# Gathered rows by halves, weights by member pairs, wide down products: one feed-forward kernel rebuilt

## The chip, the cores and the metric

The kernel runs on one core of a Trainium2 chip. The metric is the device time of one execution in microseconds (us), the lower the better. Beside it stands one profiled execution, whose trace gives the start and the length of each instruction on the engines: TensorE (PE for its products, PEld for its weight loads), VectorE (DVE), ScalarE (ACT), GpSimd (POOL) and SyncE (SP).

## The reference

Per batch element a 32x32 matrix is picked from a table by an index, x is mixed with it, and the result goes through a gated feed-forward layer whose hidden values are thinned: of each four neighbours only the two of largest size are kept.

```python
w = weights[conditions]                        # 32 indices into a table of 200 x 32 x 32
y = jnp.einsum('bct,bcd->bdt', x, w)           # x: 32 x 32 x 256, f32
h = silu(einsum('bsh,hi->bsi', y, w_gate)) * einsum('bsh,hi->bsi', y, w_up)   # 256 -> 1024
# of each 4 neighbours along i the 2 of largest abs stay, the others become 0
out = x + einsum('bsi,ih->bsh', h_sparse, w_down)                              # 1024 -> 256
```

All of it is f32. Where TensorE multiplies in its faster f32r form, an operand is split into a high part (rounded to f32r) and a low part (what is left), and three products (high x high, high x low, low x high) are summed.

## The kernel before

The 1024 rows (32 batch elements x 32) are two halves of 512 columns, the 1024 hidden values two parts q of 512, each part four members j of 128. So there are four units (half, q) of four members, 16 pairs of a gate and an up product. A pair is 12 f32r products of 512 columns (`split_product`, L444): three terms, two slices k of the contracted 256, gate and up. They go through a ring of three pairs of PSUM banks; pair n waits for `h_done` of pair n-3.

- **Start.** SP loads the 32 indices (`cond_sb`, L167), POOL gathers 32 table rows of 4 KB into 32 partitions (L185), DVE transposes them (`diagonal`, L280) and, with ACT, copies the blocks into a block-diagonal `mix_diag` (L284, L210). TensorE runs 15 products on a zeroed tile `warm` (L427) meanwhile, then mixes half 0 with 8 f32 products (L438), which the trace shows as 16 instructions, since an f32 product is two. High and low parts of y and of the weights come from ACT and DVE (L201, L290, L205, L297); the weights are read with a stride of four elements, because members are interleaved in memory. `first_gates` (L464) then starts the pairs 0 and 1.
- **Middle.** For each pair ACT makes silu (L216) and the absolute value (L223), DVE the product h (L303), and for each unit DVE compares, sums, tallies and masks (L311 to L351).
- **Down.** `down(g, q)` (L478) makes 128 rows x 256 outputs. For q = 0 the masked h is split by ACT (L231) and DVE (L363), and 12 f32r products of 256 columns follow (L493). For q = 1 four plain f32 products of 256 columns (8 instructions, L496) use h and the raw weights. Two groups are put between the pairs (`DOWN_AFTER`), the rest follows pair 15. DVE adds x (L368), SP stores, eight times.

Each engine has its own program inside a `Block`: it branches into it at the start, and all engines meet at the end of it. Two lines set the order that matters below:

```python
DOWN_AFTER = {10: [(0, 0)], 12: [(1, 0)], 15: [(0, 1), (1, 1)]}
sp.wait_ge(gather_sent, 1)      # SP and ACT send the rest of the weights when POOL has issued the gather
```

Of the kernel before, what the change touches and what calls it, by code (L numbers as in the profile page):

```python
# [5 lines left out]
def adaln_ffn(nc: bass.Bass, x: bass.AP, cond: bass.AP, cond_w: bass.AP, w_gate: bass.AP,  # L27
              w_up: bass.AP, w_down: bass.AP, out: bass.AP):
# [3 lines left out]
    i32 = mybir.dt.int32  # L32
# [3 lines left out]
    P = 128  # L36
    B, C, T = x.shape
    S, _, D = cond_w.shape
    I = w_gate.shape[1]
    NB = P // C  # L40
    NG = B // NB
    KT = T // P
    M = 4
    NQ = I // (M * P)
    NH = 2
    TH = B * D // NH
    GH = NG // NH
# [3 lines left out]
    WARM_START = 15  # L51
    LAST = len(UNITS) - 1


    SPLIT = [0, 2]
# [6 lines left out]
    x_v = x.rearrange("(g b) c t -> (b c) g t", b=NB)  # L62
    out_v = out.rearrange("(g b) c t -> (b c) g t", b=NB)
    gate_v = w_gate.rearrange("(k p) (q n) -> p k q n", p=P, q=NQ)
    up_v = w_up.rearrange("(k p) (q n) -> p k q n", p=P, q=NQ)
    down_v = w_down.rearrange("(q p j) h -> p q (j h)", q=NQ, j=M)
    table_v = cond_w.rearrange("s c d -> s (c d)")

    ctx = ExitStack()
    with ctx:  # L70
# [3 lines left out]
        def sem(name):  # L74
# [3 lines left out]
        cond_sb = sb("cond_sb", [B, 1], i32)  # L78
# [3 lines left out]
        down_hl = sb("down_hl", [P, 2, M * T], f32r)  # L82
        h_hl = sb("h_hl", [P, len(SPLIT), 2, M, TH], f32r)
        y_hl = sb("y_hl", [P, 2, NH, KT, TH], f32r)
        warm = sb("warm", [P, TH], bf16)
        silu = sb("silu", [P, 3, TH], f32)
        h = sb("h", [P, len(UNITS), M, TH], f32)
        a = sb("a", [P, 2, M, TH], f32)

        mix_row = h[0:B, 1, 0:2].rearrange("b m t -> b (m t)")  # L90
        mix_c = h[0:C, 1, 2:4].rearrange("c m t -> c (m t)").rearrange("c (d b) -> c d b", b=B)
        mix_diag = a[:, 1, 0:2].rearrange("p m t -> p (m t)").rearrange(
            "p (g b d) -> p g b d", g=NG, b=NB)
        far = sb("far", [P, 4, TH], bf16)
# [4 lines left out]
        ring = [ctx.enter_context(nc.psum_tensor(f"bank{i}", [P, TH], f32)) for i in range(2 * RING)]  # L99
        y_banks = ctx.enter_context(nc.psum_tensor("y_banks", [P, KT, TH], f32))  # L100
# [3 lines left out]
        w_in = [[sem(f"gate_in{q}") for q in range(NQ)], [sem(f"up_in{q}") for q in range(NQ)]]  # L104
        first_in = sem("first_in")
        down_in = sem("down_in")
        gather_sent = sem("gather_sent")
        mix_in = sem("mix_in")
        zero_done = sem("zero_done")
        transposed = sem("transposed")  # L110
        diag_done = sem("diag_done")
        diag_last_done = sem("diag_last_done")
# [14 lines left out]
        down_lo = sem("down_lo")  # L127
        h_hi = sem("h_hi")
        h_lo = sem("h_lo")
        warm_zero = sem("warm_zero")  # L130
        table_loaded = sem("table_loaded")
        stored = sem("stored")

        block = ctx.enter_context(nc.Block())

        def gate_bank(n):
            return ring[2 * (n % RING)]

        def up_bank(n):
            return ring[2 * (n % RING) + 1]  # L140

        def down_bank(g):

            return y_banks[:, g, 0:T] if g < 2 else ring[2 * ((PAIRS - RING + g // 2 - 1) % RING) + g % 2][:, 0:T]

# [3 lines left out]
        def diagonal_block(b):  # L149

            return mix_diag[b * C:(b + 1) * C, :, b, :], mix_c[:, :, b::NB].rearrange("c d g -> c g d")

        PIECES = [(0, w, k, k + 1) for w in range(2) for k in range(KT)] + \
                 [(q, w, 0, KT) for q in range(1, NQ) for w in range(2)]

        def pieces_until(q, w, k):
            return 1 + max(i for i, piece in enumerate(PIECES) if piece[:2] == (q, w) and piece[2] <= k)

# [388 lines left out]
```

## Time and profile before

| | us |
|---|---|
| median of 3 runs | 87.04 (87.0 to 87.06) |
| the profiled execution | 87.0 |
| its span, first to last instruction | 85.2 |
| PE busy / PEld busy | 78.5 / 64.7 |
| DVE busy / ACT busy / POOL busy | 65.9 / 35.2 / 2.6 |

The span leaves out 1.8 us of the execution, before its first and after its last instruction. Busy time says how long an engine had something in hand, not what the program waited for. A product's record is longer than the distance to the next one, as products overlap; what a product costs in a row of them is the distance of two starts. The same holds, by some 0.1 us, for DVE and ACT.

### The profile page before, as it was taken

The numbers are of one execution on the slowest core, as the hardware profiler recorded it, in microseconds if no ns is written. First come the engines' busy times: TensorE is split into PE (matmuls) and PEld (weight loads), VectorE is DVE, ScalarE is ACT, GpSimd is POOL, SyncE is SP. The second block draws the span as 40 slices with busy tenths as digits, with TensorE's granted clock in tenths as the row PEclk, the third lists the DMA queues.
The fourth block names the chain that finished last, engine by engine and source line by source line (L and its number), as shares of the span: only waits on it lengthen the run. The fifth ranks groups of instructions, "written<-read, shape, count | busy, mean of one in ns | idle before, by whom it ended". The sixth has DMA issues, their size and how long they took to land.

```text
span 85.2 us, 1047 instructions
## 1 busy us (share of the span) xinstructions
PE 78.5 (92%) x399; PEld 64.7 (76%) x399; DVE 65.9 (77%) x84; ACT 35.2 (41%) x49; POOL 2.6 (3%) x7
## 2 busy tenths in 40 slices
PE   3990899999999999999999999999999999999970
PEld 1330887898888786888898888888899999998850
DVE  0039979695379799999999999899999999950150
ACT  0194789944675255279632505225583000000000
POOL 7400000000000000000000000000000000000000
PEclk9999999999999999999999999999999999999999
DMA  1989997000000000000000000000000000043033
GB/s 13 342 226 401 358 395 296 0 8 0 0 0 0 0 0 0 0 0 0 0 0 0 12 0 0 0 4 0 0 0 0 0 8 0 0 144 102 0 123 123
DMA packets 3685, 5.44 MB, mean 64 GB/s; under 512 B 320, under 2 KB 2368, under 8 KB 3680
## 3 DMA queue, kind: packets, MB, share of 16 engines
q1 hardware_dynamic: 2816, 4.20, 14.1%
q10 hardware_dynamic: 816, 1.05, 3.6%
q0 software_dynamic: 48, 0.13, 0.5%
q8 instruction: 3, 0.05, 0.2%
q14 instruction: 2, 0.02, 0.1%
HBM read 4.33 MB, written 1.05 MB: 63 GB/s over the span
## 4 chain that ended last, share of the span: by engine, by line
PE 61%; DVE 18%; ACT 11%; DMA 4%; POOL 2%; issue 1%; POOLq 0%; DVEq 0%
PE bank L453 29%; PE bank L496 12%; PE bank L493 10%; PE y_banks L496 4%; DVE h L303 4%; DMA h<-in_L_cond_weights,cond_sb 4%; PE y_banks L493 3%; DVE far L325 3%; ACT up_hl L201 2%; PE y_banks L438 2%; DVE up_hl L290 2%; ACT gate_hl L201 2%; DVE h L280 2%; DVE gate_hl L290 2%; ACT a L223 2%; ACT y_hl L205 2%
## 5 line engine op out<-in xcount | busy, mean ns | idle before, releaser
L453 PE MATMUL bank<-y_hl,up_hl 128*128 128x512 f32 x96 | 24.4, 390 | 0.0
L453 PE MATMUL bank<-y_hl,gate_hl 128*128 128x512 f32 x84 | 21.7, 394 | 0.1
L453 PEld LDWEIGHTS bank<-y_hl,up_hl 128*128 128x128 f32 x96 | 17.9, 188 | 4.0 <-DVE up_hl L290 0.3
L453 PEld LDWEIGHTS bank<-y_hl,gate_hl 128*128 128x128 f32 x84 | 15.4, 188 | 3.9 <-DVE h L303 0.9
L223 ACT ACTIVATE a<-h 128x512 f32<-128x512 f32 x16 | 10.0, 627 | 11.5 <-DVE h L303 11.5
L216 ACT ACTIVATE silu<-bank 128x512 f32<-128x512 f32 x16 | 9.3, 588 | 9.3 <-PE bank L453 9.3
L303 DVE TENSOR_TENSOR h<-bank,silu 128x512 f32<-128x512 f32 x16 | 11.0, 685 | 1.6 <-ACT silu L216 1.5
L496 PE MATMUL bank<-down_raw,h 128*128 128x256 f32 x48 | 10.9, 379 | 0.0
L351 DVE SCALAR_TENSOR_TENSOR h<-count,h 128x512 f32<-128x512 bf16 x16 | 10.2, 685 | 0.1
L496 PEld LDWEIGHTS bank<-down_raw,h 128*128 128x128 f32 x48 | 8.9, 190 | 1.1
L493 PE MATMUL bank<-down_hl,h_hl 128*128 128x256 f32 x72 | 9.7, 290 | 0.0
L493 PEld LDWEIGHTS bank<-down_hl,h_hl 128*128 128x128 f32 x72 | 9.0, 191 | 0.2
L368 DVE TENSOR_TENSOR x_sb<-bank,x_sb 128x256 f32<-128x256 f32 x6 | 2.4, 420 | 5.8 <-PE bank L496 5.8
L311 DVE TENSOR_TENSOR far<-a 128x2048 bf16<-128x2048 f32 x3 | 6.8, 2282 | 0.0
L438 PE MATMUL y_banks<-a,x_sb 128*128 128x128 f32 x32 | 4.0, 277 | 2.7 <-DVE a L284 2.7
L280 DVE STREAM_TRANSPOSE h<-h 32x1024 f32<-32x1024 f32 x1 | 1.9, 1927 | 5.7 <-DMA h<-in_L_cond_weights,cond_sb 5.7
L438 PEld LDWEIGHTS y_banks<-a,x_sb 128*128 128x128 f32 x32 | 3.8, 192 | 3.3 <-issue 3.2
L427 PE MATMUL bank<-warm 128*128 128x512 bf16 x15 | 4.9, 495 | 1.3 <-POOL warm L182 1.3
L231 ACT ACTIVATE h_hl<-h 128x1024 fp32r<-128x1024 f32 x4 | 4.2, 1058 | 2.5 <-DVE h L351 2.5
L290 DVE TENSOR_TENSOR gate_hl<-gate_raw,gate_hl 128x512 fp32r<-128x512 f32 (+1 forms) x3 | 4.1, 1404 | 0.9 <-ACT gate_hl L201 0.9
L363 DVE TENSOR_TENSOR h_hl<-h,h_hl 128x1024 fp32r<-128x1024 f32 x4 | 4.8, 1217 | 0.0
L427 PEld LDWEIGHTS bank<-warm 128*128 128x128 bf16 x15 | 1.7, 121 | 4.0 <-issue 2.0
(33 smaller groups left out, 63.2 us busy)
## 6 DMA issues: line engine op xcount, KB each, us to landing
up_raw<-in_L_ffn_w_up SPq DMA_DIRECT2D x2, 512.0 KB, 5.7
down_raw<-in_L_ffn_w_down SPq DMA_DIRECT2D x1, 1024.0 KB, 9.2
out<-x_sb SPq DMA_DIRECT2D x8, 128.0 KB, 1.7
x_sb<-in_x ACTq DMA_DIRECT2D x1, 512.0 KB, 3.5
gate_raw<-in_L_ffn_w_gate ACTq DMA_DIRECT2D x2, 256.0 KB, 4.2
gate_raw<-in_L_ffn_w_gate SPq DMA_DIRECT2D x1, 512.0 KB, 5.8
x_sb<-in_x SPq DMA_DIRECT2D x1, 512.0 KB, 7.5
cond_sb<-in_itok_B SPq DMA_DIRECT2D x1, 0.1 KB, 1.6
```

The costliest lines, as they stand in the source:

```text
L216: nc.scalar.activation(silu[:, n % 3], gate_bank(n)[:], ACT.Silu).then_inc(silu_done, 1)
L223: nc.scalar.activation(a[:, u % 2, j], h[:, u, j], ACT.Abs).then_inc(abs_done, 1)
L290: nc.vector.tensor_tensor(w_hl[w][:, LO, q, k:end], raw_piece(q, w, k, end), w_hl[w][:, HI, q, k:end].bitcast(f32), ALU.subtract).then_inc ...
L303: nc.vector.tensor_tensor(h[:, u, j], up_bank(n)[:], silu[:, n % 3], ALU.mult).then_inc(h_done, 1)
L311: step(nc.vector.tensor_tensor(far.rearrange("p (i j) t -> p i j t", j=2), au[:, 0:2].unsqueeze(2).broadcast_to([P, 2, 2, TH]), au[:, 2:4] ...
L351: nc.vector.scalar_tensor_tensor(h[:, u, j], count[:, j], bound, h[:, u, j], op, ALU.mult).then_inc(masked, 1)
L363: nc.vector.tensor_tensor(h_hl[:, i, LO, j:j + 2], h[:, u, j:j + 2], h_hl[:, i, HI, j:j + 2].bitcast(f32), ALU.subtract).then_inc(h_lo, 1)
L427: nc.tensor.matmul(ring[0][:], warm[:, 0:P], warm[:], start=True, stop=True)
L438: last = nc.tensor.matmul(y_banks[:, k, i * P:(i + 1) * P], x_sb[:, g, k * P:(k + 1) * P], mix_diag[:, g].rearrange("p b d -> p (b d)"), s ...
L453: last = nc.tensor.matmul(dst, w_hl[w][:, s, q, k, j], y_hl[:, m, half, k], start=i == 0, stop=i == len(terms) - 1)
L493: last = nc.tensor.matmul(down_bank(g), hs[:, m, j, tokens], down_hl[:, s, cols], start=first and i_term == 0, stop=False)
L496: last = nc.tensor.matmul(down_bank(g), h[:, u, j, tokens], down_raw[:, q, cols], start=first, stop=end)
```

## The change

Arrays are laid out anew on the host, and most of the program is written again.

- **Start.** The table comes as 1600 rows of 512 B (eight pieces per entry). SP loads 128x4 numbers, DVE adds them to row numbers (`rows_sb`), POOL gathers 128 rows for each half. DVE transposes 128x128 instead of 32x1024. For half 0 and k = 0 TensorE multiplies straight from the transposed rows with 16 f32 products of 32 rows and 32 columns (`mixing_by_batch`), which take four row groups of the array in turn; for k = 1 four block-diagonal products follow. `mix_diag` is filled by DVE products with a 0/1 mask. The warm-up is 12 products on a constant that the program's prologue sets. All loads go through SP; all but the first three wait until the gather has landed.
- **Weights** come with the members in order, so ACT and DVE read them without a stride, gate first, two members at a time.
- **Down.** All four units are split. The down weights are the stationary operand, h moves with 512 columns: 12 products per unit and 128 outputs. No group stands between the pairs. The last unit's last two members, for the last 128 outputs, are cut into products of 256 columns. x is added from a transposed copy `x_t`, loaded anew; there are six outputs.
- **Low halves by DMA.** For units 0 and 1 and for the down weights, ACT writes the rounded negative into the low buffer, and a POOL DMA adds the f32 value onto it (`accum_op=ALU.add`): six transfers of 512 KB, which stand in the place of DVE subtractions. For units 2 and 3 DVE makes the low part.
- **Programs** of the engines are called one after the other, without a `Block`: no branch at the start, no meeting at the end.

```diff
-    DOWN_AFTER = {10: [(0, 0)], 12: [(1, 0)], 15: [(0, 1), (1, 1)]}
...
-        block = ctx.enter_context(nc.Block())
+        ones = nc.const_aps.tensor_like(1.0, banks[:, 0], bf16)
...
+        def sync_program(sp):
+            sp.dma_start(cond_sb[:], cond).then_inc(cond_in, 16)
+            sp.dma_start(x_sb[:, 0:GH, :], x[0]).then_inc(x_in[0], 16)
+            sp.dma_start(raw_w[0][:, 0, 0, 0:2 * P], w_gate[0, 0, 0]).then_inc(first_in[0], 16)
+            sp.wait_ge(mix_in[0], 16)
+            for k in range(1, KT):
+                sp.dma_start(raw_w[0][:, 0, k, 0:2 * P], w_gate[0, 0, k]).then_inc(first_in[k], 16)
...
+        def gpsimd_program(pool):
...
+            pool.wait_ge(rows_done, 1)
+            for half in range(NH):
+                nc.gpsimd.indirect_dma_start(
+                    out=mix_row[:, half], out_offset=None, in_=table,
+                    in_offset=bass.IndirectOffsetOnAxis(ap=rows_sb[:, half:half + 1], axis=0),
+                    engine_sem=gather_sent,
+                ).then_inc(mix_in[half], 16)
...
+            def low_h(u, j, end):
+                pool.wait_ge(h_neg, parts_until(u, j))
+                pool.dma_start(h_hl[:, u, LO, j:end], hs[u][:, j:end],
+                               accum_op=ALU.add).then_inc(h_lo_sent[u][j // 2], 16)
...
+            def negative_h(u, j, end):
+                act.wait_ge(masked, M * u + end)
+                nc.scalar.activation(h_hl[:, u, LO, j:end], hs[u][:, j:end], ACT.Copy,
+                                     scale=-1.0).then_inc(h_neg, 1)
...
+            gate_silu(14)
+            negative_h(1, 0, 2)
+            absolute(13)
+            negative_h(1, 2, 4)
+            gate_silu(15)
...
+            dve.wait_ge(cond_in, 16)
+            nc.vector.tensor_tensor(rows_sb[:], cond_sb[:, 0:NH], cond_sb[:, NH:2 * NH], ALU.add).then_inc(rows_done, 1)
+            transpose_rows(0)
...
+            def mixing_by_batch():
+                pe.wait_ge(transposed, 1)
+                pe.wait_ge(x_in[0], 16)
+                for g in range(GH):
+                    for b in range(NB):
+                        rows = slice(b * C, (b + 1) * C)
+                        last = nc.tensor.matmul(banks[:, b, g * D:(g + 1) * D], x_sb[rows, g, 0:P],
+                                                mix_w[rows, g, 0], start=True, stop=True)
...
+            def down(u, i, members=range(M)):
+                q = UNITS[u][1]
+                _, k, begin, end, bank = OUTPUTS[i]
...
+                for j in members:
+                    for m, s in ((HI, HI), (HI, LO), (LO, HI)):
...
+                        last = nc.tensor.matmul(bank[:, begin:end], down_hl[:, s, q, j, k * P:(k + 1) * P],
+                                                h_hl[:, u, m, j, begin:end],
+                                                start=(q, j, m, s) == first, stop=(q, j, m, s) == final)
...
+            for u in range(NQ):
+                for k in range(KT):
+                    down(u, k)
+            pe.wait_ge(h_done, ACC_PAIR + 1)
+            down(LAST - 1, 2)
+            down(LAST - 1, UNFINISHED)
+            down(LAST, 2)
+            down(LAST, UNFINISHED, range(HALVED[0]))
+            for i in range(UNFINISHED + 1, len(OUTPUTS)):
+                down(LAST, i, HALVED)
```

Three places of the order show it. First TensorE's start; before it stands so (`a` holds `mix_diag`, `diag_done` and `diag_last_done` say that it is filled):

```order
L427 MATMUL bank<-warm 128x512 [waits warm_zero]
L427 MATMUL bank<-warm 128x512 x14
L438 MATMUL y_banks<-a,x_sb 128x128 [waits diag_last_done,diag_done,x_in0]
L438 MATMUL y_banks<-a,x_sb 128x128 x7
L464 MATMUL bank<-y_hl,gate_hl 128x512 [waits y_hi,w_hi]
```

and now (`h` holds the transposed rows and `mix_diag`):

```order
L535 MATMUL banks<-const-bfloat16-1.0 128x512 [waits barrier_Pool_Activation_PE_DVE_SP_release]
L535 MATMUL banks<-const-bfloat16-1.0 128x512 x11
L544 MATMUL banks<-h,x_sb 128x32 [waits x_in0,transposed,w_hi]
L544 MATMUL banks<-h,x_sb 128x32 x15
L558 MATMUL banks<-h,x_sb 128x128 [waits diag_done,x_in0]
L558 MATMUL banks<-h,x_sb 128x128
L558 MATMUL banks<-h,x_sb 128x128 [waits diag_done]
L558 MATMUL banks<-h,x_sb 128x128
L585 MATMUL banks<-y_hl,gate_hl 128x512 [waits y_hi]
```

The first y no longer waits for the diagonal, and 16 small products stand where four of 128 columns stood.

Second GpSimd's program, before:

```order
L180 UNCONDITIONAL_BRANCH [waits barrier_Pool_Activation_PE_DVE_SP_gather]
L182 MEMSET warm 128x512
L183 MEMSET a 128x1024
L185 DMA h<-in_L_cond_weights,cond_sb 32x1024 [waits cond_in]
L70 UNCONDITIONAL_BRANCH
```

and now:

```order
L220 MEMSET own_block 128x4 [waits barrier_Pool_Activation_PE_DVE_SP_gather]
L223 MEMSET own_block 32x1 [waits blocks_marked]
L223 MEMSET own_block 32x1 x3
L226 DMA h<-in_table,rows_sb 128x128 [waits rows_done]
L226 DMA h<-in_table,rows_sb 128x128
L234 DMA down_hl<-down_raw 128x1024 [waits down_neg] x2
L239 DMA h_hl<-h 128x1024 [waits h_neg] x4
```

The gather now waits for a DVE instruction (`rows_done`), and six adding transfers have come behind the gathers.

Third TensorE behind the last pair, before (a stretch of it, of the f32 groups of q = 1 and the f32r groups of q = 0):

```order
L496 MATMUL y_banks<-down_raw,h 128x256 x3
L493 MATMUL bank2<-down_hl,h_hl 128x256 [waits h_lo,h_done]
L493 MATMUL bank2<-down_hl,h_hl 128x256 x11
L496 MATMUL bank2<-down_raw,h 128x256 [waits masked]
L496 MATMUL bank2<-down_raw,h 128x256 x3
```

and now (`h_lo_sent00` says that a low half has been added up by a POOL transfer):

```order
L573 MATMUL banks<-y_hl,up_hl 128x512 x6
L615 MATMUL banks<-h_hl,down_hl 128x512 [waits down_lo_sent0,h_hi,down_hi,y_lo]
L615 MATMUL banks<-h_hl,down_hl 128x512 [waits h_hi]
L615 MATMUL banks<-h_hl,down_hl 128x512 [waits h_lo_sent00]
L615 MATMUL banks<-h_hl,down_hl 128x512 [waits h_hi] x2
```

All down products are f32r with 512 columns now, and each waits for its own part of h, the low one for a transfer.

## Rows read from the trace of the kernel before

**Rows 1.** The page: busy us (share of the span) and instructions of each engine.

```profile
PE 78.5 (92%) x399; PEld 64.7 (76%) x399; DVE 65.9 (77%) x84; ACT 35.2 (41%) x49; POOL 2.6 (3%) x7
```

**Rows 2.** Stretches: length, busy PE, PEld, DVE, ACT, POOL (instructions), granted clock, DMA.

```profile
10.80:32.50 21.70, 21.59 (x102) 17.30 (x100) 16.69 (x19) 13.87 (x18) 0.00 (x0) 1.00 0.17 66
32.50:60.20 27.70, 27.69 (x133) 23.41 (x134) 27.26 (x36) 12.69 (x21) 0.00 (x0) 1.00 0.00 1
60.20:82.65 22.45, 22.44 (x137) 20.42 (x135) 16.58 (x25) 3.75 (x5) 0.00 (x0) 1.00 0.11 36
```

**Rows 3.** Timeline of TensorE's products: start, us, line, count.

```profile
16.60 1.95 PE L438 MATMUL y_banks<-a,x_sb 128*128 128x128 f32 x16
18.30 1.62 PE L453 MATMUL bank<-y_hl,gate_hl 128*128 128x512 f32 x6
...
42.16 1.52 PE L453 MATMUL bank<-y_hl,up_hl 128*128 128x512 f32 x6
43.52 1.60 PE L493 MATMUL y_banks<-down_hl,h_hl 128*128 128x256 f32 x12
44.95 1.55 PE L453 MATMUL bank<-y_hl,gate_hl 128*128 128x512 f32 x6
...
60.04 3.61 PE L496 MATMUL y_banks<-down_raw,h 128*128 128x256 f32 x16
```

**Rows 4.** Waits: waiter, releaser, us in total, times, longest.

```profile
PEld bank L453 <- DVE h L303: 0.9, 2, 0.5
```

**Rows 5.** Timeline of the end: the last DVE instruction.

```profile
82.67 0.42 DVE L368 TENSOR_TENSOR x_sb<-bank,x_sb 128x256 f32<-128x256 f32 x1 [0.44 <-PE bank L496]
```

**Rows 6.** Timeline of all engines from the start to the first gates.

```profile
0.75 0.39 SPq L167 DMA_DIRECT2D cond_sb<-in_itok_B  x1
...
2.61 0.96 POOL L185 DMA_INDIRECT h<-in_L_cond_weights,cond_sb  x1 [0.45 <-DMA cond_sb<-in_itok_B]
...
5.68 1.93 DVE L280 STREAM_TRANSPOSE h<-h 32x1024 f32<-32x1024 f32 x1 [5.68 <-DMA h<-in_L_cond_weights,cond_sb]
...
8.91 2.02 PE L438 MATMUL y_banks<-a,x_sb 128*128 128x128 f32 x16 [2.72 <-DVE a L284]
...
10.82 3.02 PE L464 MATMUL bank<-y_hl,gate_hl 128*128 128x512 f32 x12
```

**Rows 7.** The mixing line: count, duration ns min/median/max, first and last start.

```profile
L438 PEld LDWEIGHTS y_banks<-a,x_sb x32: 186/192/192, 8.9 to 18.2; 128*128 128x128 f32 x32
```

**Rows 8.** Groups of ACT: busy us, mean ns of one, idle before.

```profile
L216 ACT ACTIVATE silu<-bank 128x512 f32<-128x512 f32 x16 | 9.3, 588 | 9.3 <-PE bank L453 9.3
...
L231 ACT ACTIVATE h_hl<-h 128x1024 fp32r<-128x1024 f32 x4 | 4.2, 1058 | 2.5 <-DVE h L351 2.5
```

**Rows 9.** DMA issues of 512 KB: queue, KB, median us to landing.

```profile
x_sb<-in_x ACTq DMA_DIRECT2D x1, 512.0 KB, 3.5
...
x_sb<-in_x SPq DMA_DIRECT2D x1, 512.0 KB, 7.5
```

**Rows 10.** Timeline of DVE between pairs, two times two neighbours.

```profile
27.50 1.22 DVE L325 TENSOR_TENSOR far<-a 128x1024 bf16<-128x1024 f32 x1
28.64 0.69 DVE L303 TENSOR_TENSOR h<-bank,silu 128x512 f32<-128x512 f32 x1
...
46.63 0.68 DVE L333 TENSOR_TENSOR sums<-far 128x1024 bf16<-128x1024 bf16 x1
47.24 0.68 DVE L303 TENSOR_TENSOR h<-bank,silu 128x512 f32<-128x512 f32 x1
```

**Rows 11.** Line 70, the end of the block: ns min/median/max, first to last start.

```profile
L70 SPq COMPARE_BRANCH  x1: 33/33/33, 84.8 to 84.8; - x1
...
L70 PEldq EVENT_SEMAPHORE  x1: 51/51/51, 85.2 to 85.2; - x1
```

**Rows 12.** Timeline of the warm-up: some of TensorE's weight loads.

```profile
1.73 0.15 PEld L427 LDWEIGHTS bank<-warm 128*128 128x128 bf16 x1 [0.28 <-issue]
...
4.29 1.41 PEld L427 LDWEIGHTS bank<-warm 128*128 128x128 bf16 x7 [0.28 <-issue]
```

More of the change, by code:

```diff
@@ new lines, in scalar_program @@
+            for k in range(KT):
+                high_weights(k)
+                high_y(*Y_PIECES[k])
+            for i in range(KT, LATER):
+                high_weights(i)
+            act.wait_ge(table_loaded, 1)
+            gate_silu(0)
+            gate_silu(1)
+            absolute(0)
+            high_weights(LATER)
+            gate_silu(2)
+            absolute(1)
+            high_weights(LATER + 1)
+            high_y(*Y_PIECES[KT])
+            absolute(2)
+            gate_silu(3)
@@ new lines, in vector_program @@
+            compare(1, 2)
+            compare(1, 3)
+            sum_up(1)
+            product(8)
+            product(9)
+            tally(1)
+            mask(1, 0)
+            product(10)
+            mask(1, 1)
+            compare(2, 1)
+            product(11)
+            mask(1, 2)
+            mask(1, 3)
+            product(12)
+            compare(2, 2)
+            compare(2, 3)
+            product(13)
+            sum_up(2)
+            tally(2)
+            mask(2, 0)
+            compare(3, 1)
@@ L425, in warm_up, with tensor_program, mixing @@
+            for i in range(len(OUTPUTS)):
+                output(i)
+        def tensor_program(pe):
             def warm_up(times):
                 for _ in range(times):
-                    nc.tensor.matmul(ring[0][:], warm[:, 0:P], warm[:], start=True, stop=True)
-            def mixing(half):
+                    nc.tensor.matmul(gate_bank(0), ones[:, 0:P], ones, start=True, stop=True)
+            def mixing_by_batch():
+                pe.wait_ge(transposed, 1)
+                pe.wait_ge(x_in[0], 16)
+                for g in range(GH):
+                    for b in range(NB):
+                        rows = slice(b * C, (b + 1) * C)
+                        last = nc.tensor.matmul(banks[:, b, g * D:(g + 1) * D], x_sb[rows, g, 0:P],
+                                                mix_w[rows, g, 0], start=True, stop=True)
+                last.then_inc(mixed, 1)
+            def mixing(half, first=0):
@@ L432, in mixing @@
                     pe.wait_ge(y_lo, KT * half)
-                pe.wait_ge(diag_done, NB - 1)
-                pe.wait_ge(diag_last_done, 1)
-                for k in range(KT):
+                for k in range(first, KT):
                     for i in range(GH):
                         g = half * GH + i
+                        span = [groups.start <= g < groups.stop for groups in SPANS].index(True)
+                        if k == first and g == SPANS[span].start:
+                            pe.wait_ge(diag_done, span + 1)
                         last = nc.tensor.matmul(y_banks[:, k, i * P:(i + 1) * P],
@@ L474, in gate_up @@
                         continue
[L475 removed]
+                    last = split_product(dst, w, q, half, j)
                 last.then_inc(pair_done, 1)
[L478 to L498 removed]
@@ L514, in _ @@
[L514 to L529 removed]
+            pe.wait_ge(y_lo, len(Y_PIECES))
```

605 lines of the change are left out of this document (329 added, 276 removed).

## The prediction

> **What bounds the kernel now.** I read the page's engine table first: PE 92% busy, DVE 77%, ACT 41% [rows 1]. A busy PE alone proves little, so next the stretches: from the first gate product (10.8) to the last down product (82.65) PE has something in hand for 71.72 of 71.85 us [rows 2]. Third, the distances of starts in PE's timeline [rows 3]. Six f32r products of 512 columns take 43.52 - 42.16 = 1.36 us, 0.227 each; twelve of 256 columns take 44.95 - 43.52 = 1.43, 0.119 each; 16 mixing instructions take 18.30 - 16.60 = 1.70, 0.106 each. With these the stretch adds up. From 10.82 to 60.04 are 49.22 us; 192 gate and up products make 192 x 0.2267 = 43.5, the mixing of half 1 1.70, the two early down groups 2 x 1.43 = 2.86, together 48.1. So PE lost only 1.1 us there, 0.9 of it on `h_done` [rows 4]. From 60.04 to the last output's start at 82.67 all is down work [rows 3, 5]: 22.6, with the early groups 25.5. TensorE is the bound, and there are three places to gain: fewer PE us, an earlier first gate product, a shorter end.
>
> **The start.** In the trace [rows 6] the index load is issued at 0.75, POOL issues the gather at 2.61 (0.96 long), DVE starts on the rows at 5.68, mixing begins at 8.91 and the first gate at 10.82: 5.14 from rows to gate.
> - Until the rows. The change puts a DVE addition between index load and gather. The nearest row is the 256-column DVE output of 0.42 [rows 5]; at two columns it is less, bounds 0.1 and 0.7 with its two semaphores, I take 0.3. POOL now describes 128 rows for a half in place of 32. Bounds: nothing, or in proportion, 3 x 0.96 = 2.9. The transfer is half the bytes over four times the partitions, and I hold most of the 0.96 for fixed, so 0.3. Rows at 5.68 + 0.6 = 6.3.
> - Transpose: 1.93 us for 1024 elements a partition, 128 now: 0.25.
> - `mixing_by_batch`: 16 f32 products, 32 instructions, for which the trace has no row. Lower bound: 32 moving columns in place of 128, 0.106 / 4 = 27 ns, 0.9 us in all. Upper bound: the mixing row at 8.91, 2.02 / 16 = 126 ns, 4.0 us. The weight loads in it are 186 to 192 ns long at 106 to 126 apart [rows 7], so loads of 128 columns, not the moving ones, may set the pace, and the number of columns loaded stays. Against that four row groups take turns. I take 60 ns, the middle by ratio: 1.9 us.
> - The half's other slice, 8 instructions x 0.126: 1.0. It covers the ACT split of the first y (0.6 us, as the silu of equal size [rows 8]). With 0.2 for semaphores the first gate starts at 6.3 + 0.25 + 1.9 + 1.0 + 0.2 = 9.65, 1.15 earlier. Behind it SP sends the weights only when the rows have landed (6.3): the pieces of 128 to 256 KB land in the 3.5 us of the 512 KB row [rows 9] or less, by 9.8 to 11.5, and they are needed from 11.0 to 14 on. That is hidden; if the cover is gone, PE waits about 1 us.
>
> The Trainium skill, TensorE: Matmul & The Clock Gate, section LDWEIGHTS (loading the stationary operand), says that a load's time goes by its columns and that 32 rows take as long as 128. By its figure (columns / 1.2, 107 ns) 32 loads one after the other are an estimated 3.4 us and the sum below 82.6. The mixing row agrees on the columns; no row here has 32 rows.
>
> **Down products.** After the change: 90 of 512 columns x 0.2267 = 20.4, 12 of 256 x 0.119 = 1.4, together 21.8 against 25.5: 3.65 less. Two things make it: the f32 groups of q = 1 (64 instructions at about 0.21) become three f32r terms, and twelve of 512 cost 2.72 where two times twelve of 256 cost 2.86. All of it is on the path.
>
> **Covers that shrink.** No down group stands between pairs now, so DVE must keep PE's pace. A DVE step of 1024 bf16 columns costs 47.24 - 46.63 = 0.61, one of 512 f32 is as long (0.68 on record) and is taken at 0.60, one of 1024 f32 costs 28.64 - 27.50 = 1.14 [rows 10]. A unit has 4 products, 2 narrow and 2 wide compares, 4 sums and tallies, 4 masks: 14 x 0.60 + 2 x 1.14 = 10.7 us, against 4 x 2.72 = 10.9 on PE. That just fits; the stride that cost DVE time early is gone, so I leave 0.3 of the 1.1 us lost: 0.8 gained. The end: pair 15 is over at 9.65 + 43.5 + 1.7 + 0.2 = 55.0. From product 15 (some 56.8, as the last silu stands behind two ACT copies) DVE has 14 steps of 0.60 and 4 of 1.14, 13.0, and is through at 69.8. PE needs that last low part after 72 + 11 products, at 55.0 + 83 x 0.2267 = 73.8. So 4 us of slack.
>
> The low halves of unit 1 are the tightest. ACT's last two negations follow silu 14, which needs pair 14 (52.3): silu 0.59, negation 1.06, an absolute value of the silu's size 0.6, negation 1.06, the length of the ACT copy of 1024 columns [rows 8], so they are ready at 54.0 and 55.6. PE wants them after unit 0's 24 products, at 60.9 and 62.2: 6.9 and 6.6 us for 512 KB each, POOL's 1.2 for the issue included. Nearest rows: 3.5 us for a lone 512 KB load, 7.5 among others [rows 9]. That makes 4.7, no wait, or 8.7, a wait of 2.1. A transfer that reads both operands lies between; I take no wait and keep 2.1 for the range.
>
> **The end.** The last output is again 256 columns and 128 KB, so the last add to landing (82.67 to 84.8) stays. The meeting of the engines from 84.8 to 85.2 [rows 11] goes: 0.3, with 0.1 kept for SP's own end. The branch at the start is under 0.1 and counted at nothing.
>
> **The sum.** 1.15 + 3.65 + 0.8 + 0.3 = 5.9. The profiled execution took 87.0 (span 85.2, 1.8 around it), the median 87.04, so the two can be taken for each other: 87.0 - 5.9 = **81.1 us**.
>
> **The rivals.**
> - *The small products run one after the other* at the 126 ns of the mixing row: 4.0 in place of 1.9, 83.2. For it: the loads' length [rows 7]. Against: they stand in different row groups.
> - *The low halves come late*, as the 7.5 us load did: 2.1 more, 83.2. For it: two of them in a row on one queue, and DVE is busy 27.26 of 27.70 us between 32.5 and 60.2 [rows 2], so if POOL's issue had to wait for gaps of DVE it would find few. Against: no other traffic at that time. The Trainium skill, SBUF — State Buffer, section Who interferes with whom, says that a DVE instruction with two SBUF inputs contends with a GpSimd one that reads SBUF; by it the time would be this rival's, and no row here shows POOL beside a busy DVE.
> - *The gather pays for its 128 rows in proportion*: 2.6 more than taken, 83.7. The 0.96 us may be all rows or all fixed.
> - *The clock falls.* The granted clock reads 1.00 throughout [rows 2], yet the first seven warm-up loads start 0.427 apart and the last in 1.41 / 7 = 0.20 [rows 12]: 512 columns in 0.427 us are the 1.2 GHz level, for 3.0 us from the first product. After 2.7 us of idle PE it was still at the upper level at 8.91. Now the warm-up ends some 5.0 and the first wide product comes at 8.6, with small ones from 6.6. If it falls, another 3.0 us at half speed cost 1.5: 82.6.
> - *Slower than before.* The adding transfers are slow as such. They go one behind the other on one POOL queue, and PE can do nothing behind its wait but wait. The second low half of unit 1 must be there at 62.2; the gain of 5.9 is used up when it comes at 68.1, 12.5 us after its negation, some 5.5 us for each of the two transfers, about 95 GB/s. At 6.2 us each it comes 1.5 us later: 88.5. Unit 0's transfers would then also hold up the products 12 to 15, which reuse its buffer. For it: no row shows an adding transfer. Against: plain 512 KB landed in 3.5 us.
>
> **How the numbers follow.** Chances: forecast 0.50, small products in series 0.15, late low halves 0.13, gather 0.07, clock 0.07, slower 0.05, still faster (small products at their lower bound, no idle left: 79.5 and less) 0.03. The range: downwards 1.0 for the small products, 0.3 for the row addition and idle each, and 0.5 that several meet in part: 79.0. Upwards it takes in each single rival but the slow transfer, and half of a second: 84.2. Within 0.2% is about what a measurement of this kernel can't tell from no change. Faster by more: 0.94; same: 0.01; slower: 0.05.
>
> **What would show it.** First gate product near 9.65; mixing by batch 1.9 us long; pair 15 over near 55.0; PE without a gap of 0.3 us from there to the last down product near 76.9; waits on `h_lo_sent` absent; no barrier at the end. Wrong would be: a gap ahead of unit 1's down products (transfers), waits on `h_done` (DVE), a first gate behind 10.8 (gather or small products), 512-column products 0.427 apart (clock).

## The result and the profile after

The kernel went from 87.04 us (86.92 to 87.33, 8 executions) to 79.31 us (79.24 to 79.39, 8 executions; one more on record took 79.56): a ratio of 0.911, 95% interval 0.9099 to 0.912. The forecast was 81.1 in 79.0 to 84.2, so the direction and the range held, and the gain is 7.7 us where 5.9 were forecast. The profiled execution took 79.32, its span is 78.0, so 1.3 us lie outside the span where 1.8 did. Executions that ran over 1.5% longer than the fastest of the same program, at a lower granted clock, are left out of the times and ratios below; the profile of e_pool_add is of such an execution and is read for its clock and its start alone.

From the page, busy time by engine, GB/s in 40 slices of 1.95 us, and the chain that ended last:

```profile
PE 74.6 (96%) x362; PEld 59.7 (76%) x362; DVE 62.4 (80%) x92; ACT 42.1 (54%) x62; POOL 8.1 (10%) x17
...
GB/s 1 261 109 119 351 244 311 383 397 92 386 109 0 0 0 71 197 0 0 0 202 197 202 202 17 4 0 34 202 189 113 0 0 0 8 0 74 195 134 134
...
PE 96%; DVE 1%; issue 0%
```

TensorE lost 3.9 us of work against [rows 1] and went from 92 to 96% of a shorter span. The stretches show where it now works: the pairs, the down products, the start and the end (length, then busy time and instructions of PE, PEld, DVE, ACT and POOL, granted clock, DMA share, GB/s):

```profile
8.12:53.64 45.52, 45.52 (x211) 37.84 (x210) 40.65 (x58) 32.66 (x49) 4.24 (x5) 1.00 0.52 142
53.64:75.67 22.03, 21.99 (x103) 18.28 (x101) 19.53 (x29) 6.74 (x10) 1.02 (x2) 1.00 0.35 84
0.00:8.12 8.12, 7.05 (x52) 3.54 (x53) 1.82 (x6) 2.69 (x5) 2.88 (x11) 1.00 0.43 130
75.67:78.00 2.33, 0.00 (x0) 0.00 (x0) 0.42 (x1) 0.00 (x0) 0.00 (x0) 1.00 0.33 113
```

From the first gate product to the last down product PE has something in hand all the time. The waits of its products over the whole span are two, both ahead of the first gate, and no wait on a low half is among them; the 0.9 us that its weight loads waited on `h` [rows 4] are gone too:

```profile
PE banks L535 <- PEq L684: 0.8, 1, 0.8
PE banks L544 <- issue: 0.3, 1, 0.3
```

The start, from the timeline of all engines (the rows that answer to [rows 6]):

```profile
2.46 0.16 DVE L456 CUSTOM_DVE_ANT_0 rows_sb<-cond_sb 128x4 uint16<-128x4 uint16 x1 [2.46 <-DMA cond_sb<-in_cond]
2.92 1.20 POOL L226 DMA_INDIRECT h<-in_table,rows_sb  x1 [1.48 <-DVE rows_sb L456]
5.68 0.40 DVE L368 STREAM_TRANSPOSE h<-h 128x128 f32<-128x128 f32 x1 [3.06 <-DMA h<-in_table,rows_sb]
6.18 1.09 PE L544 MATMUL banks<-h,x_sb 32*128 32x32 f32 x32 [0.27 <-issue]
7.21 1.16 PE L558 MATMUL banks<-h,x_sb 128*128 128x128 f32 x8
8.12 0.47 PE L585 MATMUL banks<-y_hl,gate_hl 128*128 128x512 f32 x1
```

Rows still reach DVE at 5.68, as before, although the gather is issued 0.3 later and takes 0.24 longer to issue. The 32 small mixing instructions take 7.21 - 6.18 = 1.03 us, 32 ns each on average, and the first gate comes at 8.12 in place of 10.82. By their starts in the trace they go in fours: from the third four on, each begins 112 ns after the four before. That is what one block-diagonal instruction takes right behind them, (8.12 - 7.21) / 8 = 114 ns. Near the end of the pairs, again from the timeline of all engines:

```profile
52.28 1.52 PE L573 MATMUL banks<-y_hl,up_hl 128*128 128x512 f32 x6
52.96 0.85 POOL L239 DMA_DIRECT2D h_hl<-h  x1 [9.86 <-ACT h_hl L287]
53.23 0.69 DVE L436 SCALAR_TENSOR_TENSOR up_raw<-count,up_raw 128x512 f32<-128x512 bf16 x1
53.64 8.55 PE L615 MATMUL banks<-h_hl,down_hl 128*128 128x512 f32 x37
54.43 0.85 POOL L239 DMA_DIRECT2D h_hl<-h  x1 [0.61 <-ACT h_hl L287]
```

Down work starts at 53.64; 1.36 us for six products is kept as in [rows 3]. The two adding transfers for unit 1 are issued at 52.96 and 54.43, and PE needs them at 53.64 + 26 x 0.2267 = 59.5 and at 60.9. By the trace's landings they are there at 57.55 and 60.26, so PE didn't wait, and the second had 0.6 us to spare. The last output starts at 75.67, and the span ends 2.33 later, against 85.2 - 82.67 = 2.53 [rows 5, 11].

### The profile page after: what moved, and what is told of

Same layout as the page of the kernel before. It is cut to its first block, busy times and chain, and to the rows that moved or that the text cites. A ratio compares the mean times of both kernels' runs of the same rounds, so it can differ in the third digit from the quotient of the medians.

```text
span 78.0 us, 1015 instructions
## 1 busy us (share of the span) xinstructions
PE 74.6 (96%) x362; PEld 59.7 (76%) x362; DVE 62.4 (80%) x92; ACT 42.1 (54%) x62; POOL 8.1 (10%) x17
## 4 chain that ended last, share of the span: by engine, by line
PE 96%; DVE 1%; issue 0%
PE banks L573 52%; PE banks L615 28%; PE banks L535 7%; PE banks L558 4%; PE banks L585 4%; PE banks L544 1%; DVE gate_raw L451 1%
## 5 line engine op out<-in xcount | busy, mean ns | idle before, releaser
L573 PE MATMUL banks<-y_hl,up_hl 128*128 128x512 f32 x96 | 24.2, 389 | 0.0
L615 PE MATMUL banks<-h_hl,down_hl 128*128 128x512 f32 (+1 forms) x102 | 22.0, 376 | 0.0
L573 PE MATMUL banks<-y_hl,gate_hl 128*128 128x512 f32 x84 | 21.4, 390 | 0.0
L615 PEld LDWEIGHTS banks<-h_hl,down_hl 128*128 128x128 f32 x102 | 18.5, 188 | 3.6
L573 PEld LDWEIGHTS banks<-y_hl,up_hl 128*128 128x128 f32 x96 | 18.0, 188 | 3.8
L573 PEld LDWEIGHTS banks<-y_hl,gate_hl 128*128 128x128 f32 x84 | 15.7, 188 | 3.2
L262 ACT ACTIVATE silu<-banks 128x512 f32<-128x512 f32 x16 | 9.6, 597 | 10.7 <-PE banks L573 10.4
L400 DVE TENSOR_TENSOR h<-banks,silu 128x512 f32<-128x512 f32 x12 | 8.3, 688 | 3.4 <-ACT silu L262 3.3
L283 ACT ACTIVATE h_hl<-h 128x1024 fp32r<-128x1024 f32 (+1 forms) x8 | 6.7, 842 | 3.9 <-DVE h L436 3.9
L535 PE MATMUL banks<-const-bfloat16-1.0 128*128 128x512 bf16 x12 | 5.1, 614 | 0.8 <-PEq L684 0.8
```

What stands on the lines that cost most here:

```text
L262: nc.scalar.activation(silu[:, n % 3], gate_bank(n), ACT.Silu).then_inc(silu_done, 1)
L283: nc.scalar.activation(h_hl[:, u, HI, j:end], hs[u][:, j:end], ACT.Copy).then_inc(h_hi, 1)
L400: nc.vector.tensor_tensor(hs[u][:, j], up_bank(n), silu[:, n % 3], ALU.mult).then_inc(h_done, 1)
L535: nc.tensor.matmul(gate_bank(0), ones[:, 0:P], ones, start=True, stop=True)
L573: last = nc.tensor.matmul(dst, w_hl[w][:, s, q, k, j], y_hl[:, m, half, k], start=i == 0, stop=i == len(terms) - 1)
L615: last = nc.tensor.matmul(bank[:, begin:end], down_hl[:, s, q, j, k * P:(k + 1) * P], h_hl[:, u, m, j, begin:end], start=(q, j, m, s) == f ...
```

## The experiments

Each is the changed kernel with one edit. A time stands against the 79.31 us of the changed kernel, a ratio against the kernel before on the same chip. That kernel varied on these chips, so the ratios' intervals are wide and the spans or the trace decide; differences of 0.2 us and less are within what one program varied by.

### What the small mixing products bring

**e_same_rows**: same products, other order.

```diff
-                for g in range(GH):
-                    for b in range(NB):
+                for b in range(NB):
+                    for g in range(GH):
```

> The 32 small mixing instructions now stand by row group (eight in a row read the same 32 partitions) in place of taking turns. Theory A, turns between row groups are what lets a load run beside the product before it: the group goes from 1.03 us to the pace of the block-diagonal mixing, 32 x 0.107 to 0.126 = 3.4 to 4.0 us, the first gate comes at 10.5 to 11.1 and the time is 81.7 to 82.3. Theory B, the 32 moving columns alone set the pace: 1.03 us as before, first gate at 8.12, time 79.3.

82.44 us (82.28 to 82.7), ratio 0.944 (0.9363 to 0.9517). Timeline of PE, and two stretches behind it (granted clock in the third place from the right):

```profile
6.34 2.66 PE L544 MATMUL banks<-h,x_sb 32*128 32x32 f32 x32 [0.27 <-issue]
8.93 1.16 PE L558 MATMUL banks<-h,x_sb 128*128 128x128 f32 x8
9.84 4.59 PE L585 MATMUL banks<-y_hl,gate_hl 128*128 128x512 f32 x12
```

```profile
10.00:12.00 2.00, 2.00 (x7) 1.57 (x7) 1.93 (x5) 1.88 (x4) 0.00 (x0) 0.54 0.75 244
12.00:14.00 2.00, 2.00 (x7) 1.55 (x6) 1.25 (x3) 0.28 (x1) 0.00 (x0) 0.61 1.06 319
```

Theory A in its direction: with nothing but the order changed, an instruction takes (8.93 - 6.34) / 32 = 81 ns on average in place of 32, so the moving columns alone (theory B) don't set the pace. A's sum was too high. By the starts in the trace the last four, behind which no other row group follows, stand 112 ns apart, within A's price; between the first four and the last four, about two instructions start in every 112 ns, which fits two neighbouring row groups at work side by side. The edit has a second effect, which no run parts from the first: eight instructions in a row now also write one PSUM bank, where four banks took turns.

The products are 2.59 - 1.03 = 1.6 of the 3.1 us. The other half is the clock, which no theory named: behind 3.5 us of small products it fell to about the 1.2 GHz level for the first gates, 12 of which take 4.2 us in place of 2.72.

The Trainium skill, TensorE: Matmul & The Clock Gate, section Part 3: Packing small matmuls, says that a load runs beside a product in flight only where their row groups differ; the two orders, 32 and 81 ns, agree. For products of 128 rows, which take up all four row groups each, the measurement differs and decides: in e_down256 below they start 0.121 us apart with loads at work for 22.98 of 23.20 us. The Trainium skill's section on LDWEIGHTS, by which 32 rows load no faster than 128, an estimated 107 ns for the columns here, made an estimated 3.4 us in the prediction; the 112 ns of a row group by itself agree with the 107, and the 3.4 did not come because the loads did not stand one after the other.

**e_diag_first**: four block-diagonal products for the first slice too.

```diff
...
-            mixing_by_batch()
-            mixing(0, 1)
+            mixing(0)
```

> The first slice is mixed again by four block-diagonal products (eight instructions of 128 columns) in place of sixteen small ones. Theory A, the small products bring the time that the diagonals would have cost: the first diagonal is written 0.4 us after the transpose, the second at 6.87; 16 instructions of 0.114 from 6.5 on end at 8.4 to 8.5, first gate 8.5, time 79.7. Theory B, all of the miss at the start sits in them (0.9 us): first gate near 9.0, time 80.2.

80.51 us, ratio 0.9195 (0.912 to 0.9271). Its timeline at the start:

```profile
5.64 0.40 DVE L366 STREAM_TRANSPOSE h<-h 128x128 f32<-128x128 f32 x1 [3.08 <-DMA h<-in_table,rows_sb]
6.65 2.02 PE L556 MATMUL banks<-h,x_sb 128*128 128x128 f32 x16 [0.95 <-DVE h L374]
8.47 3.03 PE L583 MATMUL banks<-y_hl,gate_hl 128*128 128x512 f32 x12
```

The first gate comes at 8.47, as A said, and the span is 78.4 in all four executions, 0.4 longer. The time is not as clear: 79.68 once and 80.46 to 80.63 three times, with the same span, so 1.3 us outside the span once and 2.1 to 2.2 otherwise. What that is stays open. The small products are worth about 0.4 us of the 2.7 that the start gained, by going ahead of the diagonals; 16 instructions of 128 columns take 8.47 - 6.65 = 1.82 us, the 32 small and eight wide 1.94. So what the small ones bring is the earlier beginning, not less work.

### What brings the rows

**e_no_add**: other rows are gathered, the offset is left out.

```diff
-            pool.wait_ge(rows_done, 1)
+            pool.wait_ge(cond_in, 16)
...
-                in_offset=bass.IndirectOffsetOnAxis(ap=rows_sb[:, half:half + 1], axis=0),
+                in_offset=bass.IndirectOffsetOnAxis(ap=cond_sb[:, half:half + 1], axis=0),
...
-            dve.wait_ge(cond_in, 16)
...
-            nc.vector.tensor_tensor(rows_sb[:], cond_sb[:, 0:NH], cond_sb[:, NH:2 * NH], ALU.add).then_inc(rows_done, 1)
```

> The gather takes its row numbers straight from the loaded indices, so the addition of the chunk's offset is left out (other rows are gathered). Theory A, the addition with its two semaphores is all on the path: from 2.46 to 2.92 are 0.46 us, rows at 5.3, first gate 7.7, time 78.9. Theory B, something else that ends at the same time (the loads of x or of the first weights) holds the first gate: no more than 0.1 gained, 79.2 to 79.3.

79.28 us (79.2 to 79.41), ratio 0.9076 (0.9015 to 0.9136): theory B's number. Its timeline at the start:

```profile
2.66 1.19 POOL L226 DMA_INDIRECT h<-in_table,cond_sb  x1 [1.23 <-DMA cond_sb<-in_cond]
5.58 0.40 DVE L368 STREAM_TRANSPOSE h<-h 128x128 f32<-128x128 f32 x1 [5.58 <-DMA h<-in_table,cond_sb]
```

The gather starts 0.26 earlier and the rows come only 0.1 earlier: from the end of its issue to DVE's start are 5.58 - 3.85 = 1.73 us, where the changed kernel has 5.68 - 4.12 = 1.56. B's reason (another load ends last) isn't it, since DVE still waits for the gather. That transfer varies by itself: in the traces whose start is unedited it takes from 1.56 us (the changed kernel) to 1.74 (e_dve_lows, 5.81 - 4.07), so the price of the addition can't be read closer than to 0.1 to 0.3 us.

**e_pool_add**: POOL adds.

```diff
+            pool.wait_ge(blocks_marked, 1 + NB)
+            pool.wait_ge(cond_in, 16)
+            nc.gpsimd.tensor_tensor(rows_sb[:], cond_sb[:, 0:NH], cond_sb[:, NH:2 * NH], ALU.add).then_inc(rows_done, 1)
             pool.wait_ge(rows_done, 1)
...
-            dve.wait_ge(cond_in, 16)
...
-            nc.vector.tensor_tensor(rows_sb[:], cond_sb[:, 0:NH], cond_sb[:, NH:2 * NH], ALU.add).then_inc(rows_done, 1)
```

> The same addition by POOL itself, ahead of its gather. Theory A, the way from DVE to POOL costs more than the addition: 0.1 to 0.3 gained, 79.0 to 79.2. Theory B, POOL is slower at the addition than DVE's 0.16 us and must wait for its own write before the gather reads it: gather at 3.1 to 3.4, time 79.5 to 79.8.

79.87 us in two of four executions, a little above theory B; ratio 0.9143 (0.905 to 0.9235). In the two others, the profiled one among them, the granted clock fell, and they took 83.07 and 83.11. The timeline of the profiled one at the start:

```profile
2.52 0.19 POOL L226 TENSOR_TENSOR rows_sb<-cond_sb 128x2 int32<-128x2 int32 x1 [1.09 <-DMA cond_sb<-in_cond]
3.33 1.20 POOL L229 DMA_INDIRECT h<-in_table,rows_sb  x1 [0.62 <-POOL rows_sb L226]
6.74 1.90 PE L545 MATMUL banks<-h,x_sb 32*128 32x32 f32 x32 [1.91 <-DVE h L371]
```

From POOL's own addition to its gather are 3.33 - 2.71 = 0.62 us; from DVE's addition they were 2.92 - 2.62 = 0.30. The way over another engine is the shorter one here. And PE idled 1.91 us behind its warm-up and came back at a granted clock of 0.53 (6.7 to 14.0): what the rival of the falling clock described, at 83.11 - 79.87 = 3.2 us in place of 1.5. Since two executions of the same program had no fall, and no trace of those is kept, the idle time isn't shown to be the cause.

**e_weights_early**: the wait of the kernel before.

```diff
-            sp.wait_ge(mix_in[0], 16)
+            sp.wait_ge(gather_sent, 1)
```

> SP sends the weights once the gather is issued, as in the kernel before, in place of waiting for the rows. Theory A, the empty DMA queues are what brought the rows in 1.56 us behind the gather's issue in place of the 2.11 of before: rows at 6.2, first gate 8.6, time 79.8. Theory B, the halved row block alone did it: rows stay at 5.7, first gate 8.1, time 79.3, and the weights, which land a microsecond earlier, bring nothing since they never were late. Theory C, the first weights and x are late in turn because the loads share the engines: first gate later than the rows explain.

79.37 us (79.33 to 79.64), ratio 0.9041 (0.8958 to 0.9125). Its timeline at the start:

```profile
2.85 1.19 POOL L226 DMA_INDIRECT h<-in_table,rows_sb  x1 [1.42 <-DVE rows_sb L456]
4.07 0.33 SPq L196 DMA_DIRECT2D gate_raw<-in_w_gate  x1
4.45 0.43 SPq L197 DMA_DIRECT2D up_raw<-in_w_up  x1
5.97 0.40 DVE L368 STREAM_TRANSPOSE h<-h 128x128 f32<-128x128 f32 x1 [3.41 <-DMA h<-in_table,rows_sb]
8.41 1.87 PE L585 MATMUL banks<-y_hl,gate_hl 128*128 128x512 f32 x7
```

With weights on the DMA engines the rows need 5.97 - 4.04 = 1.93 us behind the gather's issue in place of 1.56, and the first gate is 0.3 later. That is up to 0.37 of the 0.55 of theory A, and 0.2 against the slowest transfer of an unedited start, 1.74. The trace is of the slowest of these executions, 79.64; the median of 79.37 can't be told from 79.31. So theory A is neither shown nor excluded.

### The clock and the warm-up

**e_warm0** and **e_warm20**: another number of warm-up products (the latter has 20 in the same place).

```diff
-    WARM_START = 12
+    WARM_START = 0
```

**e_warm_tile**: a tile of zeros in place of the constant.

```diff
+            nc.vector.memset(warm[:], 0.0).then_inc(warm_zero, 1)
...
-                    nc.tensor.matmul(gate_bank(0), ones[:, 0:P], ones, start=True, stop=True)
+                    nc.tensor.matmul(gate_bank(0), warm[:, 0:P], warm[:], start=True, stop=True)
```

> No warm-up. Theory A, the clock's level goes by PE's work alone: mixing and the first gates run at the lower level for 3 us from 6.2 on, as the first seven products of before did: 1.5 us more, 80.8. Theory B, the level rises by itself by the time of the mixing: 79.3.

e_warm0 took 82.65 us (82.2 to 82.8), ratio 0.9438 (0.9345 to 0.9531). Timeline of PE at the start:

```profile
6.44 1.93 PE L544 MATMUL banks<-h,x_sb 32*128 32x32 f32 x32 [6.44 <-DVE h L368]
8.30 2.08 PE L558 MATMUL banks<-h,x_sb 128*128 128x128 f32 x8
10.03 4.31 PE L585 MATMUL banks<-y_hl,gate_hl 128*128 128x512 f32 x11
```

Theory A, and the price is twice what it said: mixing 1.86 in place of 1.03, the slice 1.73 in place of 0.91, and the first gates start 0.427 apart. About seven of these twelve were at the lower level, so it lasted from 6.4 to about 13.1, not 3.0 us. The mixing also began 0.26 later than in the changed kernel. The column of the granted clock reads 1.00 all through that: it shows a fall, and not the level before the first rise, which only distances of starts tell.

> 20 warm-up products in place of 12. Theory A, the products of the constant run at the upper level after 3.0 us, only slower than a tile's because their operand is one element read over and over: all 20 are 0.427 apart, to 9.3, mixing begins 3.1 us later, time 82.4. Theory B, the level simply rose late: the loads come 0.2 apart from some point between the 12th and the 20th on, time 80.5 to 82.

The weight loads of e_warm20 in the warm-up, where the distance changes:

```profile
3.73 0.15 PEld L535 LDWEIGHTS banks<-const-bfloat16-1.0 128*128 128x128 bf16 x1 [0.28 <-issue]
4.07 2.29 PEld L535 LDWEIGHTS banks<-const-bfloat16-1.0 128*128 128x128 bf16 x11 [0.19 <-issue]
```

79.92 us, one execution: about the first eight products are 0.43 apart, the rest 0.22, so theory A falls. The change came ahead of the 12th product, from which on B expected it, and B's time was too high: mixing began at 6.78.

> The warm-up reads a tile of zeros, written by DVE, in place of the constant. Theory A, the operand's form (one element over and over) is what kept all twelve at 0.427 us: seven at 0.427, five at about 0.2, the warm-up ends some 1.1 us earlier; the time stays 79.3, as the rows set when mixing begins. Theory B, the start of PE's work within the span decides: all twelve at 0.427 again, 79.3. In both DVE's memset must not delay the row addition.

e_warm_tile took 79.56 us (79.48 to 79.72), ratio 0.9107 (0.9029 to 0.9186), warm-up from 1.21, some ten of its twelve loads 0.43 apart. Neither theory: the operand is not what decides, and the count isn't fixed either. With one and the same constant, all twelve are 0.427 apart in the changed kernel and in e_block, eight in e_late_neg and e_warm20, seven in e_pool_add. The Trainium skill, TensorE: Matmul & The Clock Gate, section What's actually happening, says that the number of products at the lower level differs from run to run of one kernel; these traces of one and the same warm-up agree.

### Block, downs, low halves

**e_block**: the five programs stand in a `Block` again.

```diff
+        block = ctx.enter_context(nc.Block())
...
-        def tensor_program(pe):
+        @block.tensor
+        def _(pe):
...
-        tensor_program(nc.tensor)
```

> The five programs stand in a block again, each in its own body, nothing else changed. Theory A, the 0.5 us that the time outside the span lost, and the 0.3 to 0.4 us of the engines' meeting, both come from leaving the block: span 78.3 to 78.4, 1.8 us outside it, time 80.1. Theory B, only the meeting belongs to the block and the time outside the span comes from something else: 79.6. Theory C, the block costs nothing: 79.3.

80.23 us (80.14 to 80.41), ratio 0.9202 (0.9187 to 0.9217): theory A. Spans 78.3 to 78.5, and 1.8 to 1.9 us outside the span in each of six executions, against 1.3. So 0.9 us come with the block, over half of it where the span doesn't see it. Why that part is there isn't shown, and e_diag_first had 2.1 to 2.2 us outside the span in three executions without a block.

**e_down256**: each 512-column down product as two.

```diff
-                        last = nc.tensor.matmul(bank[:, begin:end], down_hl[:, s, q, j, k * P:(k + 1) * P],
-                                                h_hl[:, u, m, j, begin:end],
...
+                        for c in range(begin, end, TH // 2):
+                            last = nc.tensor.matmul(bank[:, c:c + TH // 2], down_hl[:, s, q, j, k * P:(k + 1) * P],
+                                                    h_hl[:, u, m, j, c:c + TH // 2],
...
```

> The 90 down products of 512 columns are made as 180 of 256 columns. Theory A, the length of the moving side is worth what the forecast took: 90 x (2 x 0.119 - 0.2267) = 1.0 us more, 80.3. Theory B, products of 256 columns are held back by their loads (about 0.19 us long): 180 x 0.19 against 90 x 0.2267 would make 13.8 us more, 93; anything between tells how much of a load is hidden.

The stretch of its down products (columns as above):

```profile
53.70:76.90 23.20, 23.19 (x193) 22.98 (x191) 19.51 (x29) 6.73 (x10) 1.02 (x2) 1.00 0.33 80
```

80.57 us (80.55 to 80.58), ratio 0.9243 (0.9225 to 0.9261): 1.26 more, of which 23.20 - 22.03 = 1.17 lie in this stretch, A's 1.0 with a bit on top. 192 products take 23.2 us, 0.121 each, and the loads are at work for 22.98 of 23.20 us, where they were for 18.28 of 22.03. Theory B falls: the loads, 0.19 long, run beside the products.

**e_dve_lows**: unit 1's low halves on DVE, `SENT = 1`.

```diff
-    SENT = 2
+    SENT = 1
...
-            negative_h(1, 0, 2)
...
-            negative_h(1, 2, 4)
...
             product(15)
+            low_h(1, 0, 2)
+            low_h(1, 2, 4)
```

> Unit 1's low halves are subtracted by DVE (two steps of 1.22 us behind product 15) in place of two negations on ACT and two adding transfers. Theory A, DVE has less slack than those 2.45 us at the end: its last low part now ends at 70.3, 72.75 then, where PE wants it at about 72.2, so 0.5 to 1.0 us more: 79.8 to 80.3. Theory B, DVE catches up, or the silu and product 15, which no longer stand behind negations, give it back: 79.3.

79.82 us (79.76 to 79.97), ratio 0.9155 (0.9136 to 0.9174): A, at its lower end. DVE's last low parts, from the timelines of the changed kernel and of this one:

```profile
68.41 1.89 DVE L442 TENSOR_TENSOR h_hl<-h,h_hl 128x512 fp32r<-128x512 f32 x3
```

```profile
70.83 1.89 DVE L440 TENSOR_TENSOR h_hl<-h,h_hl 128x512 fp32r<-128x512 f32 x3
```

They are over at 70.3 and 72.7, and the 84th down product, which needs the last of them, would start at 53.64 + 83 x 0.2267 = 72.5. By the starts in the trace PE is held earlier, too: 0.24 us at the 57th and 58th down products, which need unit 2's last low part, and 0.16 at the 78th and 79th, which need unit 3's second. Another 0.13 is a later start of the mixing. So two of the adding transfers are worth about 0.5 us, and it is DVE's time that PE waits for.

**e_late_neg**: unit 1's negations behind the last absolute value.

```diff
             gate_silu(14)
-            negative_h(1, 0, 2)
             absolute(13)
-            negative_h(1, 2, 4)
             gate_silu(15)
             absolute(14)
             absolute(15)
+            negative_h(1, 0, 2)
+            negative_h(1, 2, 4)
```

> Unit 1's two negations stand behind the last absolute value in place of behind silu 14 and absolute value 13, so both adding transfers start some 4.5 us later. Theory A, PE can do nothing behind its wait: negations over at 58.7 and 59.7, landed 4.6 us or more after their issue, at 63.3 and 65.0 to 66; PE wants them at 59.5 and 60.9 and loses 4 us: 83.3. Theory B, two transfers on one queue add up to the 6 to 8 us each that unit 0's took: 85 to 87.

85.67 us (85.06 to 85.88), ratio 0.9793 (0.9728 to 0.9858). Its timeline, and two stretches (granted clock in the third place from the right):

```profile
58.88 1.79 POOL L239 DMA_DIRECT2D h_hl<-h  x2 [15.73 <-ACT h_hl L287]
63.56 8.81 PE L615 MATMUL banks<-h_hl,down_hl 128*128 128x512 f32 x27 [3.81 <-DMA h_hl<-h]
```

```profile
56.00:64.00 8.00, 4.19 (x18) 3.22 (x17) 7.35 (x10) 4.53 (x5) 1.70 (x2) 0.86 0.51 96
64.00:72.00 8.00, 8.00 (x27) 6.20 (x27) 7.96 (x13) 2.46 (x4) 0.00 (x0) 0.71 0.18 35
```

A's wait, to 0.2 us: 3.81 on the transfer. But B's time, and not for B's reason. Behind the wait the granted clock is 0.71, and 27 products take 8.81 us where 27 x 0.2267 are 6.1. So with the lower clock behind it the wait costs another 2.5 us or so, and the granted clock was down in all four executions. The transfers themselves took 63.56 - 58.88 = 4.7 us from the first issue; PE stalls for the second until 66.10, 2.5 us later: 512 KB in 2.5 us are 206 GB/s, as the 202 GB/s in the slices of the page.

## Why the prediction came out as it did

The gain by its terms, in us of the profiled executions:

| term | forecast | measured | from |
|---|---|---|---|
| first gate earlier | 1.15 | 2.70 | 10.82 - 8.12 |
| down products | 3.65 | 3.47 | 25.5 - 22.03 |
| covers, idle among the pairs | 0.8 | 0.84 | 49.22 - 2.86 - 45.52 |
| end of the span | 0.3 | 0.20 | 2.53 - 2.33 |
| outside the span | 0 | 0.48 | 1.8 - 1.32 |
| sum | 5.9 | 7.7 | 87.0 - 79.32 |

- **The bound** was read rightly: TensorE, in three places. Down products and idle came out within 0.2. e_down256 prices the width of the products: about 1.2 of the 3.5; the rest is put down to the f32 groups of q = 1, which are gone, and no run took that apart.
- **The start was mis-sized**, and that is the main miss. Forecast 9.65 for the first gate, measured 8.12, in four pieces. `mixing_by_batch`: 1.9 forecast, 1.03 measured (-0.87). The value taken, 60 ns, was the middle of two bounds, and the trace is near the lower one of 27 ns, but not for the reason that gave it. That bound counted the moving columns, a quarter of 128; the trace shows four instructions in the 112 ns of one wide instruction, and with the same columns and no turns the average is 81 ns (e_same_rows). That both come to a quarter is luck; the four row groups stood in the prediction as the argument against the upper bound. The rows: 6.3 forecast, 5.68 measured (-0.62). The 0.3 for the addition and the 0.3 for 128 rows hold at the gather (0.31 later, 0.24 longer), but the transfer behind it takes 1.56 us in place of the 2.11 of [rows 6], and the forecast had left that part as it was. It had noted that SP now waits for the rows, and counted only what that delays. Whether the freed queues or the halved block of rows brought the 0.55 stays open: e_weights_early has at most 0.37 of it in its trace, and no clear loss of time. Then +0.15 for the transpose (0.40, not 0.25) and -0.19 for the slice and its semaphores.
- **Time outside the span was left as it was**, at 1.8, and it is 1.3. The step that failed is the price of the block: it was read from the two rows that the span shows [rows 11], as 0.3 for the meeting of the engines and nothing for the rest. e_block gives 0.9 for it; 0.3 to 0.5 of that lie in the span, and the larger part outside.
- **Low halves**: no wait, as taken. The transfers took 57.55 - 52.96 = 4.6 and 60.26 - 54.43 = 5.8 us from issue to landing, where the prediction's bounds were 4.7 and 8.7. The margin of the second is small, 0.6 us. The slack of DVE at the end, forecast 4, is about 2: its last low part ends at 70.3, and PE wants it at 72.5; e_dve_lows, with 2.45 us more on DVE, lost 0.5.
- **The rivals.** Small products in series didn't happen; partly in series, with the clock behind them, they cost 3.1 in e_same_rows, not 2.1. The clock didn't fall in the changed kernel: between the warm-up's end at about 5.9 and the mixing at 6.18 PE hardly idles, since the warm-up was slower and the rows earlier than forecast. That the warm-up ran so long was luck: all twelve products were at the lower level, while in e_late_neg only eight were, and PE idled 1.21 us. Late low halves were priced at the wait alone (2.1); e_late_neg shows a wait of 3.8 costing 6.4. By that the rival that ends slower than before would have decided earlier than at 68.1. DVE did not hold POOL's issue off until a gap: the issue at 52.96 runs beside the DVE step at 53.23, which reads two operands and takes its usual 0.69 us. What the issue would take beside an idle DVE no row shows. The gather in proportion to its rows fell: 1.20 against 0.96 us for four times the rows.
- **The chances.** 79.31 lies in the case "still faster", 79.5 and less, to which the prediction gave 0.03. It named the small products at their lower bound and no idle left. The small products did come there; the rows (0.62) and the time outside the span (0.48), which it did not name, made the larger part of the 1.8 us that the forecast missed.

## What to carry to other kernels

Small products of 32 rows should take turns between row groups, and with them between PSUM banks, as here: that is the difference between 32 and 81 ns. A wait in front of TensorE isn't worth its length alone: ask what the clock does behind it, and put the work so that PE idles no more than now. And the span isn't the time: a program's frame can cost outside it too, which only the difference between the execution's time and its span shows.

## What was not expected of the hardware

- 32x32 f32 products with a 128-column load take 32 ns each on average across four row groups at the upper clock, 58 at the lower (e_warm0), and 81 with eight in a row in the same rows, where the last four, by themselves, start 112 ns apart.
- With an idle TensorE of 1.91 us (the profile of e_pool_add), with one of 3.81 us (e_late_neg), and after 3.5 us of small products with no idle (e_same_rows) the granted clock fell to about half; after 1.21 us of idle (the start of e_late_neg) and after 2.72 us (the profile of the kernel before, [rows 6]) it didn't. So the length of the idle time alone doesn't tell.
- Of the warm-up products of one constant, seven (e_pool_add) to all twelve (the changed kernel) stood at the lower level, by the execution.
- Indices added by DVE reach POOL's gather in 0.30 us, indices added by POOL itself in 0.62.
- A 512 KB adding transfer from SBUF to SBUF moves at 202 to 206 GB/s, with DVE busy for 7.35 of 8.00 us beside it.
- One edit (e_diag_first) changed the time outside the span between 1.3 and 2.2 us at an equal span. Its cause is open.
